# Wider target blocks in a four-layer graph network kernel: 256 nodes instead of 128, two products for each tile of edges

**Profiler page.** The page is one execution under the profiler, slowest core; times in us unless marked ns, Lnnn a source line. Parts: engine busy times, 40 slices in busy tenths (PEclk is TensorE's granted clock), DMA queues, the critical chain, the costliest instruction groups (busy, mean ns, idle before and its releaser), DMA issues. The chain is left out here.

```text
span 26004.9 us, 205646 instructions
## 1 busy us (share of the span) xinstructions
PE 9560.9 (37%) x48787; PEld 7187.9 (28%) x48788; DVE 9490.6 (36%) x22635; ACT 2172.3 (8%) x5844; POOL 16016.4 (62%) x16948
## 2 busy tenths in 40 slices
PE   2555555433333333333434352333333111111136
PEld 1332222223333333222222232333333111111136
DVE  6666656533333333222222232222222322222236
ACT  4000000000000000000000010000000111111137
POOL 2665656666666664666666626666666566666677
PEclk7555555555555555666666675555555555555568
DMA  3222222222222223122222242222223222222247
GB/s 96 79 78 77 78 76 73 61 56 54 54 54 54 52 54 49 48 50 52 53 48 53 50 105 52 54 54 54 56 54 51 63 72 71 71 71 71 70 137 243
DMA packets 1003852, 1785.49 MB, mean 69 GB/s; under 512 B 351076, under 2 KB 459905, under 8 KB 1003252
## 3 DMA queue, kind: packets, MB, share of 16 engines
q1 hardware_dynamic: 483012, 1127.44, 13.6%
q0 software_dynamic: 513696, 654.80, 11.7%
q10 hardware_dynamic: 7056, 2.21, 0.0%
HBM read 1279.11 MB, written 510.79 MB: 69 GB/s over the span
## 5 line engine op out<-in xcount | busy, mean ns | idle before, releaser
L1109 POOL DMA_INDIRECT arena<-table,arena x6464 | 6114.9, 946 | 3597.0 <-issue 1943.6
L1207 PE MATMUL psum<-arena 128*128 128x64 f32 x19392 | 4039.4, 370 | 9049.1 <-issue 7936.2
L1207 PEld LDWEIGHTS psum<-arena 128*128 128x128 f32 x19392 | 3959.5, 293 | 9399.2 <-issue 9071.0
L1160 DVE TENSOR_TENSOR arena<-arena,psum 128x64 f32 x9696 | 2154.2, 222 | 9680.0 <-remote 4342.0
L700 POOL DMA_INDIRECT rec<-arena x3125 | 3002.0, 961 | 2343.0 <-issue 1907.5
L1109 POOL DMA_INDIRECT arena<-ptable,arena x3232 | 3057.4, 946 | 2025.8 <-issue 981.2
L1274 POOL DMA_INDIRECT rec<-arena x3232 | 3183.1, 985 | 1795.4 <-issue 954.1
L477 PE MATMUL psum<-arena 128*128 128x196 bf16 (+1 forms) x4375 | 1380.1, 429 | 2235.1 <-DVE arena L608 1207.5
L1352 PE MATMUL psum<-arena 128*128 x3232 | 589.7, 363 | 3875.1 <-DVE arena L1301 2631.5
L1301 DVE CAST arena<-psum 128x1536 bf16<-128x1536 f32 x404 | 710.4, 1758 | 3437.1 <-remote 3235.4
L1352 PEld LDWEIGHTS psum<-arena 128*128 128x128 bf16 x3232 | 354.8, 110 | 4067.0 <-issue 3981.1
(11 more groups left out here) (211 smaller groups left out, 10875.1 us busy)
## 6 DMA issues: line engine op xcount, KB each, us to landing
arena<-rec SPq DMA_DIRECT2D x303, 1408.0 KB
arena<-rec SPq DMA_DIRECT2D x440, 488.0 KB
arena<-in_edge SPq DMA_DIRECT2D x625, 232.0 KB
arena<-rec SPq DMA_DIRECT2D x404, 352.0 KB
arena<-table,arena POOLq DMA_INDIRECT x6464
rec<-arena POOLq DMA_INDIRECT x6357
table<-arena SPq DMA_DIRECT2D x196, 512.0 KB
arena<-ptable,arena POOLq DMA_INDIRECT x3232
```

The source lines that it names most:

```text
L1109: nc.gpsimd.indirect_dma_start(rows[q][:, j * D:(j + 1) * D], None, tab, bass.IndirectOffsetOnAxis(ap=idx[:, j, field:field + 1], axis=0)) ...
L1160: v.tensor_tensor(block_sum, block_sum, ps[q % SB][:, j * D:(j + 1) * D], ALU.add).then_inc(s_add[j], 1)
L1207: last = nc.tensor.matmul(ps[q % SB][:, j * D:(j + 1) * D], hot[q % SB][:, j * P:(j + 1) * P], rows[q][:, j * D:(j + 1) * D], start=True, ...
```

**Old kernel.**

| what | value |
|---|---|
| median of 3 runs | 26013.57 us (26011.44 to 26023.83) |
| the profiled execution | 26007.19 us, its span 26004.9 us |
| GpSimd busy | 16016.4 us, 62% |
| TensorE busy | 9560.9 us, 37% |
| VectorE busy | 9490.6 us, 36% |
| ScalarE busy | 2172.3 us, 8% |
| mean granted clock of TensorE | 0.546 of full |
| DMA | 69 GB/s over the span |

**Task.**

```python
h = relu(layernorm(x)); x = x + relu(segment_sum((h @ W0)[src, type] * weight, dst))      # layer 0
h = relu(layernorm(x)); Y = relu(concat(h[src], edge_attr_64) @ M_W.T + M_b)              # layer 1
x = x + relu(concat(h, segment_sum(Y, dst)) @ U_W.T + U_b)
h = relu(layernorm(x)); x = x + segment_sum(h[src] @ W2[type], dst)                       # layer 2
h = relu(layernorm(x)); agg = segment_sum(h[dst] + edge_attr_16 @ We + be, src)           # layer 3
x = x + layernorm(relu(((1 + eps) * h + agg) @ W1 + b1) @ W2l + b2) * gamma + beta
```

**Change tried.** Blocks of targets become 256 nodes wide (49 blocks, 3176 tiles, 397 groups). A tile's one-hot is 256 lanes wide, and two products go into PSUM, one for each half. In a gather stage TensorE first zeroes a PSUM window of 1024 columns with two products of zeros, then adds each tile's products at a column held in a register; VectorE adds the whole window to the sums once a group. The edge weight, and in layer 1 the edge term, are applied to the gathered rows by VectorE; before, the weight was put into the one-hot, and the edge term was added by TensorE. Record loads now wait for the products of the group that held the buffer. The ring of one-hots has 3 places (4 before), that of PSUM sums 2 windows (4 before). In the scatter stage each tile has two transposes and two products. Target counting takes 25 passes of VectorE (49 before); source counting 20 of VectorE (7 before) and 58 of ScalarE (84 before). Padding edges gather the table row of their own partition (row 0 before), and their scatter goes to spare rows of their own (dropped before by a bound on the index). A cut of the diff:

```diff
 RING = 4
-TILES = -(-((E + NB * (P - 1)) // P) // (G * RING)) * G * RING
+WIDEN = 2
+NS = NB // WIDEN
+TILES = -(-((E + NS * (P - 1)) // P) // G) * G
 GROUPS = TILES // G
 SLOTS = TILES * P
 NPAD = NB * P
...
-PAIRS = NB // 2
-SD = 7
+PAIRS = -(-NS // 2)
+SD = 20
 COUNT = 1 << 12
...
+WIN = G * WIDEN * D
...
-        rec = nc.dram_tensor("rec", (SLOTS + SPARE * G * P, RW), F32).ap()
-        rec2 = nc.dram_tensor("rec2", (SLOTS2, ROW), BF16).ap()
+        rec = nc.dram_tensor("rec", (SLOTS, RW), F32).ap()
+        slots = nc.dram_tensor("rec2", (SLOTS2 + RS * G * P, ROW), BF16).ap()
...
             link(v.memset(pad.bitcast(I32)[:, R_SLOT:R_SLOT + 1], SKIP))
+            link(v.tensor_copy(pad.bitcast(I32)[:, R_GIDX:R_GIDX + 1], pidx))
+            link(v.tensor_copy(pad.bitcast(I32)[:, R_SRC:R_SRC + 1], pidx))
...
 
-            for k, keyi in ((0, key), (1, ints[:, COLS:2 * COLS])):
-                link(v.tensor_scalar(tmp, keyi, 8, None, ALU.arith_shift_right))
+            for k, keyi, shift in ((0, key, 9), (1, ints[:, COLS:2 * COLS], 8)):
...
+                v.tensor_scalar(blkd[:, c:c + w], tps[j % 2][:, 0:w], -float(1 + P - NB), float(WIDEN * D),
                                 ALU.add, ALU.mult).then_inc(s_blk, 1)
             dve.wait_ge(s_blk, len(TC) + 1)
+            link(v.tensor_scalar(blkd, blkd, float((NS - 1) * WIDEN * D), None, ALU.min))
 
 
 def record_stage(nc, sem, a, b, psum, iotaf, ident, identb, epsc, ints, flts, srcl, keys, off, padq, lasts, x, rec, rec2, table):
...
-    hot = [b.take(G * P) for _ in range(SB)]
-    assert b.at <= ARENA - NB * D
+    spare = Buffers(shared)
+    rel, bases, zeros = spare.take(TILES, I32), spare.take(GROUPS, I32), spare.take(256, BF16)
+    hot = [spare.take(G * LANES) for _ in range(2)] + [b.take(G * LANES)]
...
-    ps = [psum[:, 512 * k:512 * (k + 1)] for k in range(SB)]
...
+    ps = [psum[:, WIN * k:WIN * (k + 1)] for k in range(2)]
...
-                        wait_earlier(sp, s_sum[q], i)
-                    sp.dma_start(loads[k].rearrange("p (g w) -> p g w", g=LG), recg[:, bass.ds(i * RG + k * LG, LG), :]).then_inc(s_ld[k], 16)
+                for k in range(-(-groups // LG)):
+                    n = min(LG, groups - k * LG)
+                    wait_earlier(sp, s_mm, (i - 1) * RG + (k + 1) * LG)
+                    sp.dma_start(loads[k][:, 0:n * G * RW].rearrange("p (g w) -> p g w", g=n),
+                                 recg[:, bass.ds(i * RG + k * LG, n), :]).then_inc(s_ld[k], 16)
             peeled(sp, TURNS, step)
...
+            firsts = blkd.rearrange("p (w t) -> p w t", t=G)[:, :, 0:1]
+            v.tensor_scalar(bases.rearrange("p (w o) -> p w o", o=1), firsts, float((NS - G) * WIDEN * D), None, ALU.min).then_inc(s_const, 1)
+            for h in range(WIDEN):
+                v.tensor_scalar(iotap[:, h * P:(h + 1) * P], iotaf, float(h * P), None, ALU.add).then_inc(s_const, 1)
+            v.memset(zeros, 0.0).then_inc(s_places, 1)
             v.memset(acc, 0.0).then_inc(s_const, 1)
-            dve.wait_ge(s_const, 2)
+            dve.wait_ge(s_const, 2 + WIDEN)
+            v.tensor_tensor(rel.rearrange("p (w t) -> p w t", t=G), blkd.rearrange("p (w t) -> p w t", t=G),
+                            bases.rearrange("p (w o) -> p w o", o=1).to_broadcast([P, GROUPS, G]), ALU.subtract).then_inc(s_places, 1)
 
             def one_hots(i, q):
-                n = i * RG + q
-                r = recs[q].rearrange("p (j w) -> p j w", w=RW)
-                lanes = r[:, :, R_DSTL:R_DSTL + 1].to_broadcast([P, G, P])
-                ones = hot[q % SB].rearrange("p (j w) -> p j w", w=P)
-                dve.wait_ge(s_ld[q // LG], i * 16 + 16)
-
-                wait_earlier(dve, s_mm, n - (SB - 1))
+                if q % LG == 0:
+                    dve.wait_ge(s_ld[q // LG], i * 16 + 16)
+                v.tensor_tensor(hot[q % HB].rearrange("p (j w) -> p j w", w=LANES), iotas,
+                                fields(q, R_DSTL, 1).to_broadcast([P, G, LANES]), ALU.is_equal).then_inc(s_hot[q], 1)
+
+            def edge_terms(i, q):
+                r3 = rows[q].rearrange("p (j f) -> p j f", f=D)
+                dve.wait_ge(s_g[q], i * (16 * G) + 16 * G)
                 if weighted:
-
-                    wait_earlier(dve, s_hot[(q - 1) % RG], i + min(q, 1))
-                    same3 = same.rearrange("p (j w) -> p j w", w=P)
-                    v.tensor_tensor(same3, iotas, lanes, ALU.is_equal).then_inc(s_is, 1)
-                    dve.wait_ge(s_is, n + 1)
-                    v.tensor_tensor(ones, same3, r[:, :, R_W:R_W + 1].to_broadcast([P, G, P]), ALU.mult).then_inc(s_hot[q], 1)
+                    v.tensor_tensor(r3, r3, fields(q, R_W, 1).to_broadcast([P, G, D]), ALU.mult).then_inc(s_row, 1)
                 else:
-                    v.tensor_tensor(ones, iotas, lanes, ALU.is_equal).then_inc(s_hot[q], 1)
-
-            def add_group(i, q):
-                dve.load(regs, blkd[0:1, bass.ds(i * (RG * G) + q * G, G)])
-                ats = [dve.snap(reg, min_val=0, max_val=(NB - 1) * D) for reg in regs]
-                n = i * RG + q
-                dve.wait_ge(s_mm, n + 1)
-                if not isinstance(n, int):
-                    n = dve.snap(n, min_val=1, max_val=GROUPS)
-                for j in range(G):
-                    block_sum = acc[:, bass.ds(ats[j], D)]
-
-                    if j == 0:
-                        wait_earlier(dve, s_add[G - 1], n)
-                    elif j == 1:
-                        n1 = n + 1
-                        if not isinstance(n1, int):
-                            n1 = dve.snap(n1, min_val=1, max_val=GROUPS)
-                        dve.wait_ge(s_add[0], n1)
-                    else:
-                        dve.wait_ge(s_add[j - 1], n1)
-                    v.tensor_tensor(block_sum, block_sum, ps[q % SB][:, j * D:(j + 1) * D], ALU.add).then_inc(s_add[j], 1)
-
-            def step(i, groups=RG):
+                    v.tensor_tensor(r3, r3, fields(q, R_Q, D), ALU.add).then_inc(s_row, 1)
+
+            def add_window(i, q):
+                w = i * RG + q
+                dve.load([reg], bases[0:1, bass.ds(w, 1)])
+                at = dve.snap(reg, min_val=0, max_val=(NS - G) * WIDEN * D)
+                dve.wait_ge(s_mm, w + 1)
+
+                wait_earlier(dve, s_add, w)
+                sums = acc[:, bass.ds(at, WIN)]
+                v.tensor_tensor(sums, sums, ps[q % 2], ALU.add).then_inc(s_add, 1)
+
+            def step(i, groups=RG, after=RG):
                 for q in range(groups):
-                    if groups == RG or q + AHEAD < groups:
+                    if q:
+                        add_window(i, q - 1)
+                    elif not isinstance(i, int) or i:
+                        add_window(i - 1, RG - 1)
+                    if q + AHEAD < groups + after:
                         one_hots(i + (q + AHEAD) // RG, (q + AHEAD) % RG)
-                    if q:
-                        add_group(i, q - 1)
-                    elif not isinstance(i, int) or i:
-                        add_group(i - 1, RG - 1)
+                    if (weighted or relu_q) and q + 1 < groups + after:
+                        edge_terms(i + (q + 1) // RG, (q + 1) % RG)
 
             for q in range(AHEAD):
                 one_hots(0, q)
-            peeled(dve, TURNS, step)
-            step(TURNS, REST)
-            add_group(TURNS, REST - 1)
+            if weighted or relu_q:
+                edge_terms(0, 0)
+            peeled(dve, TURNS - 1, step)
+            step(TURNS - 1, RG, REST)
+            step(TURNS, REST, 0)
+            add_window(TURNS, REST - 1)
 
         @block.scalar
         def _(act):
             if relu_q:
                 def step(i, groups=RG):
                     for q in range(groups):
-                        act.wait_ge(s_sum[q], i + 1)
-                        nc.scalar.activation(rows[q], ps_q[q % 2], ACT.Relu).then_inc(s_msg, 1)
+                        act.wait_ge(s_row, i * RG + (q + 1))
+                        nc.scalar.activation(rows[q], rows[q], ACT.Relu).then_inc(s_msg, 1)
                 peeled(act, TURNS, step)
                 step(TURNS, REST)
 
         @block.tensor
         def _(pe):
-            def add_terms(i, q):
-                n = i * RG + q
-                pe.wait_ge(s_g[q], i * (16 * G) + 16 * G)
-                wait_earlier(pe, s_msg, n - 1)
-                nc.tensor.matmul(ps_q[q % 2], ident, rows[q], start=True, stop=False)
-                nc.tensor.matmul(ps_q[q % 2].rearrange("p (j f) -> p j f", f=D), ident,
-                                 recs[q].rearrange("p (j w) -> p j w", w=RW)[:, :, R_Q:RW], start=False, stop=True).then_inc(s_sum[q], 1)
+            regs = [pe.alloc_register(f"{name}_in{j}") for j in range(G)]
 
             def products(i, q):
                 n = i * RG + q
+
+                wait_earlier(pe, s_add, n - 1)
+                for c in range(0, WIN, 512):
```

(101 more changed lines are left out.)

49 lines of the change are left out of this document (25 added, 24 removed).

**Predicted.** The prediction took GpSimd's pace of issuing indirect transfers to bound the gather and scatter stages. Its sum was 26014 - 505 (tiles, counting, padding) + 1830 (TensorE) - 450 (VectorE), about 26900 us, between 24600 and 29000 us.

**Effect.** The kernel now needs 10.9% more time.

The changed kernel takes 28836.76 us (median of 8 runs, 28818.79 to 28866.37), the kernel before 26012.5 us (8 runs, 25979.52 to 26053.78). The ratio is 1.1086, with a 95% interval of 1.1074 to 1.1098. The profiled execution took 28808.28 us, its span is 28806.5 us.

What follows compares the result with a forecast made beforehand.

Steps and rivals of the forecast that it cites:

- The tiles that go: Three gather stages and scatter stage: 56 of 3232 tiles fewer in each, at 1.42 to 1.52 us, saving 330 us.
- The counting passes: Start of the kernel: 26 counting passes of ScalarE at 2.9 us go, saving 75 us.
- The padding: Ends of the stages: padding no longer gathering one and the same row may shorten them, saving 100 us, a guess.
- A quarter of TensorE's added work is paid: Gather stages: added TensorE time costs a quarter of itself, 1.8 us a group in first and third, 1.0 in second: 1830 us.
- the 1.2 us for zeroing two banks: Gather stages: TensorE's zeroing of two PSUM banks adds some 1.2 us a group.
- the passes were taken at their mean of 0.37 us: Gather stages: TensorE makes 32 passes a group instead of 16, at 0.37 us each, adding 5.9 us.
- The steps of "2.5 us" and "1.2 us": While GpSimd issues, single TensorE passes were said to start 2.5 us apart, VectorE's additions 1.2 us apart.
- VectorE's eight additions made one: Gather stages: VectorE adds once instead of eight times but builds one-hots twice as wide, giving back perhaps 450 us.
- the rival forecast: Gather stages: VectorE's additions hold the rings, doubled passes hide, about 1 us less a group; 24300 us; chance of faster 0.39.

**Why the prediction missed: the right direction, for a third of the size.**

**The main cause.** A load of records for four groups now waits for the products of the last of the four, and TensorE has twice the passes to make. TensorE does not run evenly beside GpSimd's indirect transfers: it runs at full rate, a pass every 0.22 us, from some us after GpSimd stops until GpSimd has issued 12 to 15 transfers again, then passes start 0.7 to 2.8 us apart until GpSimd stops again. In the changed kernel's first stage such a run at full rate makes 87 to 138 passes, 120 in the middle, which is three to four groups of 32 passes, and the load asks for four. So the end of the fourth group often crawls, the load is issued late, it takes 7 us until GpSimd goes on, and GpSimd, which bounds the stage, stands for 14 to 19 us in every 57. All its waits in the gather stages but its own pace rose from 2698 to 5610 us. The kernel before with only these two things put in (each product issued twice, loads waiting for the products) took 28367 us, beside 28439 us of the changed kernel and 25821 us of the kernel before on the same chip: the pair accounts for 2546 of 2617 us. Alone they took 26754 us and 26744 us. And the changed kernel with loads of one group instead of four took 26711 us. TensorE's clock is not the cause: in the second gather stage the kernel with the pair kept 0.64 of the full clock and the changed kernel has 0.50, and both take 14.2 to 14.3 us a group there.

**The tiles that go** (330 us of the forecast) did go, but each of the 3176 left costs 1.77 to 1.78 us to issue where it had cost 1.43 to 1.53 us, so nothing of it can be seen in the sum.

**The counting passes** (75 us): right. ScalarE's passes of 2.9 us went from 84 to 58 and from 243.8 to 168.3 us, and the first records go out 86 us earlier; VectorE's counting passes changed in number as well and were not taken apart.

**The padding** (100 us, a guess): wrong. From the last gather of a stage to the next stage's first transfer it was 153, 391 and 132 us, and is 151, 394 and 139 us. Nor were the last gathers slow before: the last 50 of a stage took 70 to 72 us, 1.4 us each, no slower than the stage as a whole. There was nothing to shorten.

**A quarter of TensorE's added work is paid** (1830 us): this is the step that failed. The price was read from the difference between the second and third gather stages, and put down to four more long passes in the second. The same doubling of passes, alone in the kernel before, cost 0.0 and 0.2 us a group in the first and third stages (11.6 us a group both times) and 1.8 us in the second (14.0 against 12.2 us); it was priced at about 1.5 us in the first and third. The second stage differs by more than its passes: there a record load waits for TensorE's added terms too, and with the doubled passes GpSimd's waits for records in 2000 us of it rose from 186 to 558 us. What costs is not the work as such but whose end frees the next load of records. That the loads now wait for the products was known from the change, and the forecast gave it no term; alone it costs 0.7 to 0.9 us a group, and together with the doubled passes the two cost 2.0 to 2.25 us. Measured, the three stages went up by 2.6, 2.0 and 2.8 us a group (last gather less first, over 404 and 397 groups), not by 1.8, 1.0 and 1.8 less VectorE's share. That the kernel got slower was forecast from a price that does not hold where most of it was charged, so the direction was in part luck.

Two smaller terms of that sum: the 1.2 us for zeroing two banks had no row of the kernel before behind it, and came out as two passes of 0.62 us a group; the passes were taken at their mean of 0.37 us, which mixes stages at two clocks, and cost 0.405 us. The steps of "2.5 us" and "1.2 us" between single passes and single additions are the idle times; from start to start it is 2.8 and 1.4 us.

**VectorE's eight additions made one** (450 us given back): not seen. The kernel before with doubled products and late loads keeps VectorE's eight additions and takes 28367 us, the changed kernel with one addition 28439 us. VectorE stood idle for 12504 us before its additions, so its shorter work is spent waiting. That is also why the rival forecast, in which each stage came near to GpSimd's own pace, did not happen.

**The scatter stage** had no term of its own but the fewer tiles, and took 186 us more. GpSimd's waits there for VectorE's copy of the products rose from 841 to 1208 us, and each tile has two transposes and two products. On the chip where the pair was put into the kernel before, whose scatter stage is that of before, the same two numbers are smaller: 4821 us against 4896 us of the changed kernel, with waits of 828 and 969 us. So 75 to 186 us are the scatter stage's, and no run took them apart.

**What stays open.** With one-group loads the changed kernel still takes 12.6 us a group and 3.5% more than the kernel before, where doubled products alone left the first and third stages at 11.6 us. With the second product left out and the loads as they are it takes 13.2 us, where late loads alone gave the kernel before 12.3 us in those stages. So the rest of the change costs some 1 us a group where one of the two causes is lifted, though next to both it shows only 72 us in all. The depth of the rings (two windows, three one-hots), the order of VectorE's work and the zeroing are candidates, not taken apart; the places in registers are worth 0.3 to 0.5 us. Nor is it shown what makes TensorE and VectorE crawl. The Trainium skill, in "Runtime: NRT & Kernel Launch", section "Instruction fetch mechanics", says that an engine's instruction memory is refilled in blocks of 16 KiB, 256 instructions. The traces do not bear out such a refill as the cause of the crawl: the instruction queues moved only 1.2 MB in the whole changed kernel, and the full rate does not end after a fixed number of instructions. With doubled products alone, in the first stage, it ends after 71 to 79 passes where GpSimd's pause was short, in the changed kernel after 87 to 138, and both times when GpSimd has issued 12 to 15 transfers.

**What to carry to other kernels.**

Where one engine feeds another through a ring, ask how many groups of work must end before the next refill may start, and whose end that is: with a refill of four groups a ring of twelve lets GpSimd be as few as nine groups ahead of the engine that frees it, and the load took 7 us more. Change the size of the refill together with the work of the engine that frees it. Work added to an engine that is not the bound was free in two stages here, and cost 1.8 us a group in the one whose loads waited for that engine, and the engine's busy share does not tell which; the waits of the engine that bounds the stage do.

**What the runs showed of the hardware.**

- While GpSimd issued an indirect transfer every 1.25 us, TensorE's passes started up to 2.8 us apart, a few 3.5 us, and in the kernel before VectorE's additions 1.4 us apart, with nothing named that they waited for; most steps are multiples of 0.7 us (idle of 0.43, 1.14, 1.84 and 2.53 us before passes of 0.27 us). After a pause of GpSimd the same passes took 0.22 us each.
- In the changed kernel's first stage full rate came back 3 to 10 us after GpSimd's last transfer and lasted 15 to 19 us, 12 to 15 transfers, into its next run. With doubled products alone, in the same stage, it lasted 14.6 to 16.1 us, 12 or 13 transfers, after a short pause. As the transfers always come 1.25 us apart, no run tells whether the time or the number of transfers ends it.
- The granted clock of TensorE stayed at 0.50, which is 1.2 GHz, in the changed kernel's gather stages, with TensorE busy for 7.8 of 14.2 us a group (2980 of 5500 us in the first stage); the bursts were at that clock, 6.93 us for 32 passes. With doubled products and late loads TensorE was busy for 24.4 us of 25 us (8053 to 8078 us), and the granted clock was 0.50 there too.
- Two changes that alone cost 0 and 0.7 us a group in the first gather stage cost 2.25 us together, so adding up what single parts cost would have missed most of it.
